# Routed experts: the loop ends one tile earlier, and a closing step without up products does the last tile

## The diff under test

The unconditional loops of ScalarE, VectorE and TensorE end 4 iterations earlier, and the conditional ones start there. Iteration t now runs if the count is above t + 1, so that there is one iteration fewer than tiles. Behind the loop a closing step on each of the three engines does what the last iteration did, apart from the up products, `silu`, the turning of the next tile and the split of the weights; the waits and the slices of that step take the tile's index from a register. VectorE computes the offset of the last tile's output buffer beside the count. GpSimd gathers one tile fewer.

```diff
+            link(v.tensor_scalar(last_at[:, :], used[:, :], -1.0, None, ALU.add), base)
+            link(v.tensor_scalar(last_at[:, :], last_at[:, :], 1, 9, ALU.bitwise_and, ALU.logical_shift_left), base)
             dve.sem_inc(s_route, 1)
...
-                    with pool.If(n_used > t + 2):
+                    with pool.If(n_used > t + 3):
                         gather(t + 4)
...
-            with act.Fori(0, LT // 4) as j:
+            with act.Fori(0, LT // 4 - 1) as j:
                 for k in range(4):
                     routed(j * 4 + k, k % 2)
             n_used = act.value_load(used[0:1, :], min_val=LT, max_val=RT)
-            with act.Fori(LT // 4, RT // 4) as j:
+            with act.Fori(LT // 4 - 1, RT // 4) as j:
                 for k in range(4):
-                    with act.If(n_used > j * 4 + k):
+                    with act.If(n_used > j * 4 + (k + 1)):
                         routed(j * 4 + k, k % 2)
+
+            side = act.value_load(last_at[0:1, :], min_val=0, max_val=D)
+            last = n_used - 1
+            wait_alone(act, s_gT_ps, n_used + 2 * TT)
+            gT_copies()
+            wait_alone(act, s_y, n_used + Y0)
+            wait_alone(act, s_added, n_used * 16)
+            a.activation(ysb[:, :, :].rearrange("p k d -> p (k d)")[:, bass.ds(side, D)], b_y[0][:, :], ACT.Copy,
+                         scale=row_w[:, bass.ds(last, 1)]).then_inc(s_ycp, 1)
...
-            with dve.Fori(0, LT // 2) as j:
+            with dve.Fori(0, LT // 2 - 2) as j:
                 for k in range(2):
                     routed(j * 2 + k)
             n_used = dve.value_load(used[0:1, :], min_val=LT, max_val=RT)
-            with dve.Fori(LT // 2, RT // 2) as j:
+            with dve.Fori(LT // 2 - 2, RT // 2) as j:
                 for k in range(2):
-                    with dve.If(n_used > j * 2 + k):
+                    with dve.If(n_used > j * 2 + (k + 1)):
                         routed(j * 2 + k)
+            wait_alone(dve, s_gT_h, n_used + 2 * TT)
+            gT_rests()
...
-            with pe.Fori(0, LT // 4) as j:
+            with pe.Fori(0, LT // 4 - 1) as j:
                 for k in range(4):
                     routed(j * 4 + k, k, j * 16 + (16 + (k + 2) // 4 * 16))
             n_used = pe.value_load(used[0:1, :], min_val=LT, max_val=RT)
-            with pe.Fori(LT // 4, RT // 4) as j:
+            with pe.Fori(LT // 4 - 1, RT // 4) as j:
                 for k in range(4):
-                    with pe.If(n_used > j * 4 + k):
+                    with pe.If(n_used > j * 4 + (k + 1)):
                         routed(j * 4 + k, k, j * 16 + (16 + (k + 2) // 4 * 16))
+
+            r = pe.value_load(tile_tab[0:1, IN_RING, bass.ds(n_used - 1, 1)], min_val=SLOT[0], max_val=SLOT[-1])
+            wait_alone(pe, s_g, n_used + (2 * TT + 1))
+            turns_of_g()
+            wait_alone(pe, s_ycp, n_used + 1)
+            wait_alone(pe, s_gT_l, n_used + 2 * TT)
+            downs(r, 0, True, True).then_inc(s_y, 1)
```

More of the change, by code:

```diff
@@ L216, in flamingo_kernel @@
         used = sb("used", [P, 1], I32)
+        last_at = sb("last_at", [P, 1], I32)
         first_i = sb("first_i", [P, E], I32)
@@ L531, in gT_hi, with gT_copies @@
                 act.wait_ge(s_gT_ps, u + 1)
+                gT_copies()
+            def gT_copies():
                 a.activation(gT_h[:, :, :].rearrange("p c n -> p (c n)")[:, 0:2 * P], b_gT[:, 0:2 * P], ACT.Copy)
@@ L693, in gT_lo, with gT_rests @@
                 dve.wait_ge(s_gT_h, u + 1)
+                gT_rests()
+            def gT_rests():
                 v.tensor_tensor(gT_l[:, :, :].rearrange("p c n -> p (c n)")[:, 0:2 * P], b_gT[:, 0:2 * P],
@@ L1039, in turn_g, with turns_of_g @@
                 pe.wait_ge(s_g, u + 2)
+                turns_of_g()
+            def turns_of_g():
                 for c, w in enumerate(FCH):
@@ L1045, in down, with downs @@
                 pe.wait_ge(s_gT_l, u + 1)
+                return downs(r, k, start, stop)
+            def downs(r, k, start, stop):
                 n, last = 0, 3 * len(FCH) - 1
```

## The computation

```python
x = x + tanh(g_xattn[0]) * xattn(layernorm(x), ctx_1024, Wq, bq, Wk, bk)       # (4, 512, 512)
X = layernorm(x).reshape(-1, 512)                                              # 2048 tokens
scores = sigmoid(X @ gate_w.T)
_, idx = top_k(scores + router_bias, 2)                                        # 2 of 8 experts
w = take(scores, idx) / sum(take(scores, idx))
y = einsum('eth,ehd->etd', silu(X @ W1[e]) * (X @ W3[e]), W2)                  # inner width 352
x = x + tanh(g_ffn[0]) * (sum_e(w * y) + shared(X))
```

## Where the time went without the edit

| | before |
|---|---|
| median of 3 runs | 651.56 us |
| profiled execution | 651.01 us, span 649.2 us |
| TensorE busy | 580.8 us (89%) |
| VectorE, ScalarE, GpSimd busy | 315.6, 235.6, 191.0 us |
| mean granted TensorE clock | 0.948 of full speed |
| tiles scattered to the output (L490) | 37 |

### Its profile

How to read it: one execution, slowest core, us unless ns; L and a number is a source line. 1 busy time by engine, 2 the same in 40 slices (tenths; PEclk the granted TensorE clock), 3 DMA queues, 4 the chain that set the end, 5 groups by cost and what they waited for, 6 DMA issues and landing times.

```text
span 649.2 us, 11336 instructions
## 1 busy us (share of the span) xinstructions
PE 580.8 (89%) x3226; PEld 522.9 (81%) x3227; DVE 315.6 (49%) x666; ACT 235.6 (36%) x469; POOL 191.0 (29%) x178
## 2 busy tenths in 40 slices
PE   3576999999999999998848989999999999999991
PEld 2455898888988898888747879989899898999890
DVE  2425446444644554448869334444444444444441
ACT  1624442244413451321100224544444443544441
POOL 4864003000200000223340304344344343344341
PEclk9657999999999999998968989999999999999997
DMA  6983200200002000275603254466534755435441
GB/s 215 313 270 124 105 0 1 98 0 0 0 32 97 0 0 0 77 265 170 238 1 139 66 204 74 89 203 166 132 66 82 216 119 158 90 65 86 77 71 27
DMA packets 22438, 67.16 MB, mean 103 GB/s; under 512 B 2768, under 2 KB 3024, under 8 KB 21648
## 3 DMA queue, kind: packets, MB, share of 16 engines
q0 software_dynamic: 10928, 29.45, 20.4%
q1 hardware_dynamic: 11488, 37.44, 16.4%
HBM read 48.27 MB, written 18.61 MB: 103 GB/s over the span
## 4 chain that ended last, share of the span: by engine, by line
PE 66%; DMA 13%; DVE 9%; issue 5%; POOL 4%; ACT 2%; SPq 0%; ACTq 0%; POOLq 0%; DVEq 0%
PE bank L1019 39%; PE bank L1051 18%; DMA out<-ysb,row_idx 5%; DMA xs<-xn_dram,row_idx 4%; PE bank L1026 3%; DMA acc<-x 3%; PE bank L1041 3%; PE bank L1176 2%; POOL ring_l L431 2%; POOL out L490 1%; PE bank L1160 1%; DVE st L718 1%; DMA ring_h<-wall 1%; ACT ysb L644 1%; DVE tile_hot L914 1%
## 5 line engine op out<-in xcount | busy, mean ns | idle before, releaser
L490 POOL DMA_INDIRECT out<-ysb,row_idx x37 | 69.2, 1870 | 155.7 <-ACT ysb L644 132.9
L1019 PE MATMUL bank<-ring_h,xT_h 128*128 x304 | 102.5, 337 | 3.8 <-issue 2.2
L1019 PE MATMUL bank<-ring_h,xT_l 128*128 x304 | 98.7, 325 | 0.0
L1019 PE MATMUL bank<-ring_l,xT_h 128*128 x304 | 98.4, 324 | 0.0
L1019 PE MATMUL bank<-ring_h,xTs_h 128*128 128x352 f32 (+2 forms) x272 | 91.1, 335 | 0.0
L1051 PE MATMUL bank<-ring_h,gT_h 128*128 (+3 forms) x207 | 83.6, 404 | 7.3 <-DVE gT_l L696 7.3
L1019 PE MATMUL bank<-ring_h,xTs_l 128*128 128x352 f32 (+2 forms) x272 | 88.1, 324 | 0.0
L1019 PE MATMUL bank<-ring_l,xTs_h 128*128 128x352 f32 (+2 forms) x272 | 88.1, 324 | 0.0
L1051 PE MATMUL bank<-ring_l,gT_h 128*128 (+3 forms) x207 | 82.1, 397 | 0.0
L1051 PE MATMUL bank<-ring_h,gT_l 128*128 (+3 forms) x207 | 81.9, 396 | 0.0
L997 DVE TENSOR_TENSOR ring_l<-raw_l,ring_h x37 | 48.2, 1303 | 39.5 <-ACT ring_h L641 38.1
(11 more groups left out here) (186 smaller groups left out, 1000.7 us busy)
## 6 DMA issues: line engine op xcount, KB each, us to landing
raw_l<-wall SPq DMA_DIRECT2D x6, 2196.0 KB, 8.2
ring_h<-wall POOLq DMA_DIRECT2D x16, 549.0 KB, 5.1
raw<-wall SPq DMA_DIRECT2D x8, 549.0 KB, 3.6
raw_l<-wall SPq DMA_DIRECT2D x8, 549.0 KB, 3.4
acc<-x SPq DMA_DIRECT2D x4, 1024.0 KB, 6.4
xn_dram<-rows SPq DMA_DIRECT2D x16, 256.0 KB, 2.0
out<-acc SPq DMA_DIRECT2D x4, 1024.0 KB, 4.9
ctx_f<-ctxT SPq DMA_DIRECT2D x4, 512.0 KB, 4.7
```

The lines of the kernel that those rows point to most:

```text
L490: pool.indirect_dma_start(out, bass.IndirectOffsetOnAxis(row_idx[:, t:t + 1], 0), ysb[:, t % 2, :], None, compute_op=ALU.add).then_inc(s_a ...
L1019: o = t_.matmul(out, s, m, start=(n == 0), stop=(n == 3 * len(pairs) - 1))
```

## A guess before measuring

TensorE was taken to bound the routed stage, and a chain of down products, copy, scatter and drain to end the program. Later down products (+4.8) and half clock (+2.1) sum to +6.9 us: 658.4 us, range 655.2 to 660.6.

## Measured

Change in run time: +1.3%.

| | before | after |
|---|---|---|
| median | 652.13 us (650.03 to 655.19, 6 runs) | 660.42 us (659.65 to 662.8, 6 runs) |
| ratio, 95% interval | 1 | 1.0127, 1.0104 to 1.0149 |
| span of the profiled execution | 649.2 us | 658.6 us |

The kernel became slower by about 8.3 us. The forecast was 658.4 us, in a range of 655.2 to 660.6 us: the result lies 2.0 us above the forecast and 0.2 us under the range's upper end.

The account below looks back on a forecast made before the run.

Parts of the forecast that it names:

- The main cause: Behind the loop: 20 skips, formerly hidden under the last scatter, now precede the closing step; slower by over 0.3% given 0.92.
- The wait up to the down products: Ahead of the last tile's down products: they start near 637.6 instead of 632.83, 4.8 us later.
- which engine comes last: At the loop's end: TensorE out of its skips near 635.0, VectorE near 636.6, then some 0.9 us for wait and rests.
- VectorE's walk: VectorE's skips ahead of the closing step: start at 628.8, 7.7 us for 20, out near 636.6.
- The half clock: TensorE's nine last down products: after about nine idle microseconds they take about twice their 2.1 us, 2.1 us more.
- The hand-over to the scatter: From down products to last scatter: no term of its own; the scatter moves from 636.38 to about 643.3.
- The other side: Skips run ahead, hidden under queued products: only removed products count, less some 2 us latency; 648.9 us; faster by over 0.3%: 0.04.
- 4.65 us of removed work: Last iteration's unused up products, from 628.18 to the first down product at 632.83: removal alone worth up to 4.65 us.

## Looking back

### Why the prediction was right, and what was mis-sized

**The main cause.** The prediction said that the closing step stands behind the loop's skipped iterations, that they had been hidden behind the last work, and that they now lie ahead of it. That is what happened. The change made the kernel slower by 1.27% (652.13 to 660.42 us). With the conditional loops of TensorE, ScalarE and VectorE ended where the count of 37 tiles ends, and everything else of the change kept, the kernel took 650.33 us beside 650.24 us of the kernel before: the loss is the 20 skipped iterations. With 12 skips left it took 655.41 us, 0.42 us of the tail for each skip taken away. In the kernel before, 16 skips fewer on these engines changed nothing (ratio 1.0005). The terms were less exact than the range suggests: +6.9 us forecast, +8.4 us measured in the tail, and 660.42 us is only 0.2 us inside the range.

**The wait up to the down products: +4.8 us forecast, +6.12 measured.** The step that failed is which engine comes last. The prediction had TensorE out of its skips first and the gate's rest held by VectorE's skips. In the trace after, TensorE's last branch of the loop is at 636.5, its load of the tile's ring slot follows (312 ns), and its turns start at 637.59 and give ScalarE its input only at 638.57; VectorE, out of its skips at 638.1, waits for ScalarE and starts at 639.21. The prediction had left out the load and the register waits between skips and turns, and had not sized the turns at half the clock (0.88 us instead of 0.49). VectorE's own chain ends 0.87 us earlier: with TensorE's walk alone taken out, the down products come only that much sooner and the kernel still takes 658.24 us, beside 650.24 of the kernel before. The other 0.45 us lie mostly in VectorE's walk: with the loop's own steps it takes 8.2 us, where 7.7 were forecast for the 20 skips.

**The half clock: +2.1 us forecast, +1.94 measured.** TensorE sat idle for 8.12 us, the granted clock was 0.50 of full speed, the lower of its two levels, and the nine down products took 3.57 us from first to last start instead of 1.86, and the last of them 0.63 us instead of 0.40. This term was right.

**The hand-over to the scatter: 0 forecast, +0.33 measured.** From the start of the last product to the scatter it is 2.25 us instead of 1.69, 0.56 us more. Of these, 0.23 us are the longer last product at half the clock, counted above. The other 0.33 us or so are the closing step's own: ScalarE's copy starts 0.66 us behind the end of the last product, where it was 0.32 us, and it is 0.65 us also where TensorE runs at the full clock, in the kernel without skips and with twelve useless products ahead of the down products. The prediction had no term for it.

**The other side: 648.9 us forecast if the skips were hidden.** Without them the time is that of the kernel before, not 2.7 us less. The removed up products had kept TensorE's clock up: they are gone, TensorE idles for 2.34 us, and the down products take 3.26 us from first to last start. With twelve useless products put into that gap the clock stays full and they take 1.96 us, but then the last scatter waits for the landing of the one before it, and the tail is 0.86 us shorter than in the kernel before. So of the 4.65 us of removed work between the loop and the down products 0.86 us came out in that trace, and the ratio of 0.9992 (0.9977 to 1.0007) does not separate that from none.

**What stays open.** Which part of the 0.33 us is ScalarE's semaphore waits and which its register operations was not tried apart. GpSimd's 19 skips behind the last scatter, which end right ahead of the closing drain, were in every kernel; whether the drain would start earlier without them is not known. The loops were ended at fixed numbers that suit the count of 37; a loop that ends at the count itself was not built.

### What to carry to other kernels

A step put behind a loop whose unused iterations are skipped waits for the skips of each engine that takes part in it, and the engine whose chain ends last sets its start; before work is moved behind such a loop, find in the rows of the branches where each sequencer stands when it is needed. Work removed from the last stage is worth only what the next limit leaves: here a clock that falls in the gap, and then the chain of scatters. What an idle engine does in the last microseconds, such as skipping, can be free in one place (16 skips fewer behind the last tile: ratio 1.0005) and on the critical path in another (8 skips fewer ahead of it: 3.37 us of the tail).

### What the runs showed of the hardware

- Eight skipped iterations fewer took 3.37 us out of the tail, 0.42 us each. The walk of TensorE's sequencer over 20 of them, with the steps of the loop around them, takes 9.4 us, 0.47 each. A branch that jumps over the iteration takes 208 ns in its records; the four that enter the loop's body, in the same loop, 68 to 75 ns:

```profile
L1240 PEldq COMPARE_BRANCH  x4: 68/72/75, 600.7 to 620.4; - x4
```

  VectorE's take 56 ns and ScalarE's 45 ns (medians), and the whole skip still 0.41 us (8.2 us for 20) on VectorE and 0.32 us (6.4 us for 20) on ScalarE. The Trainium skill, in "Advanced Engine Details and Errata", section "Control Flow Timing", gives about 108 ns for compare-and-branch; none of these rows shows that figure, and the measurement decides.
- TensorE's clock fell to half after 2.34 idle microseconds, with products already running again (skips taken out, nothing put in their place): 1.00 up to 630, 0.83 in the next microsecond, 0.50 in the one behind it. With twelve useless products in the gap, so that TensorE idled for 0.41 us, it stayed at 1.00.
- GpSimd's drain at the end took 7.10 to 7.18 us in every run. In six of the seven traces it started 0.1 to 0.2 us behind the last branch of GpSimd's own skips (641.6 and 641.8 in the kernel before); in the seventh, that of the change, records of these branches are missing. The skips begin behind the last scatter, so each delay of that scatter showed in the end time.
